# Transposes of an eight-core attention and mixture layer: from TensorE with evictions to transposing DMAs

**Trace summary.** One profiled execution on the slowest core, in us unless ns is written; L12 is line 12 of the kernel. 1 busy time (PEld: TensorE's weight loads), 2 busy tenths in 40 slices (PEclk: granted clock), 3 DMA queues, 4 the chain that ended last, 5 costly groups with the idle time before them and its releaser, 6 DMA issues.

```text
span 869.8 us, 15700 instructions; the slowest of 8 cores (859.8 to 869.8 us)
## 1 busy us (share of the span) xinstructions
PE 842.8 (97%) x5585; PEld 454.5 (52%) x5585; DVE 361.4 (42%) x845; ACT 343.9 (40%) x747; POOL 157.8 (18%) x218
## 2 busy tenths in 40 slices
PE   4999999999999999999999999999999999999993
PEld 1445555555555555555555554444545666655551
DVE  1121255455645545555555555465553000022245
ACT  0221354655556556555555555101122222223434
POOL 7000021121212212222121223002112000002224
PEclk9999999999999999999999999999999999999997
DMA  9999802241322404222340217938803900006225
GB/s 156 182 167 174 138 1 50 49 98 32 67 50 50 89 12 98 49 49 55 93 98 2 88 32 164 283 114 152 139 1 58 214 20 1 2 1 135 108 98 197
DMA packets 14483, 77.48 MB, mean 89 GB/s; under 512 B 1728, under 2 KB 2624, under 8 KB 7488
## 3 DMA queue, kind: packets, MB, share of 16 engines
q0 software_dynamic: 10224, 57.51, 36.2%
q1 hardware_dynamic: 4032, 18.63, 5.6%
q10 hardware_dynamic: 144, 0.26, 0.1%
HBM read 124.47 MB, written 9.44 MB: 154 GB/s over the span
## 4 chain that ended last, share of the span: by engine, by line
PE 92%; DMA 3%; issue 1%; POOL 1%; DVE 1%; ACT 1%; POOLq 0%; DVEq 0%; ACTq 0%
PE p L850 63%; PE no L850 12%; DMA ws_a<-wsp 3%; PE p L808 2%; PE no L808 2%; PE no L1091 1%; PE aw L1091 1%; PE tb L1032 1%; PE tb L1022 1%; PE no L1000 1%; PE aw L916 1%; PE tb L946 1%; PE st L893 1%; PE no L992 1%; PE aw L808 1%
## 5 line engine op out<-in xcount | busy, mean ns | idle before, releaser
L850 PE MATMUL p<-s_a,xfm_a 128*128 128x512 bf16 x1152 | 260.4, 379 | 0.0
L850 PEld LDWEIGHTS p<-s_a,xfm_a 128*128 128x128 bf16 x1152 | 111.2, 98 | 123.9
L850 PE MATMUL p<-x2fm_a,s_a 128*128 128x384 bf16 x512 | 87.5, 326 | 0.0
L850 PE MATMUL p<-s_a,ofm_a 128*128 128x512 bf16 x336 | 76.1, 379 | 0.0
L1664 POOL TENSOR_SCALAR dg_a<-cbs,psf_a 128x128 bf16<-128x128 bf16 x64 | 38.0, 603 | 181.4 <-DVE psf_a L1157 181.4
L1673 POOL TENSOR_TENSOR ng_a<-ng_a,gt_a 128x512 f32<-128x512 f32 x36 | 45.7, 1270 | 138.0 <-ACT gt_a L1373 138.0
L850 PE MATMUL p<-xfm_a,wq_a 128*128 128x384 bf16 x384 | 66.2, 326 | 0.0
L850 PEld LDWEIGHTS p<-x2fm_a,s_a 128*128 128x128 bf16 x512 | 48.4, 97 | 32.1 <-issue 0.6
L850 PE MATMUL p<-xfm_a,wk_a 128*128 128x384 bf16 x384 | 64.4, 326 | 0.0
L1203 DVE TENSOR_TENSOR okb_a<-no,rr_a 128x256 f32<-128x256 f32 x36 | 15.3, 424 | 105.6 <-ACT rr_a L1373 105.6
L850 PE MATMUL no<-s_a,ofm_a 128*128 128x512 bf16 x240 | 54.4, 379 | 0.0
(11 more groups left out here) (164 smaller groups left out, 1133.1 us busy)
## 6 DMA issues: line engine op xcount, KB each, us to landing
s_a<-w1p POOLq DMA_DIRECT2D x10, 1024.0 KB, 14.2
x_a<-x_main SPq DMA_DIRECT2D x9, 1024.0 KB, 14.3
s_a<-wvp POOLq DMA_DIRECT2D x8, 1024.0 KB, 18.0
s_a<-wgp POOLq DMA_DIRECT2D x8, 1024.0 KB, 12.2
s_a<-wop POOLq DMA_DIRECT2D x8, 1024.0 KB, 15.1
y<-x_a SPq DMA_DIRECT2D x16, 512.0 KB, 2.8
wq_a<-wqp POOLq DMA_DIRECT2D x4, 1024.0 KB, 8.5
wk_a<-wkp POOLq DMA_DIRECT2D x4, 1024.0 KB, 9.1
```

The lines of the kernel that those rows point to most:

```text
L850: m = t.matmul(P[u.key][:, 0:w], lhs(kk), rhs(kk), start=kk == 0, stop=kk == KC - 1)
```

**Old kernel.**

| | before |
|---|---|
| time, median of 3 | 871.2 us |
| profiled execution | 871.31 us, span of its slowest core 869.8 us |
| spans, role a / role b cores | 869.2 to 869.8 / 859.8 to 862.4 us |
| PE busy | 842.8 us (97%) |
| ACT, DVE, POOL busy | 343.9, 361.4, 157.8 us |
| SyncE's DMA queue (q1) | 18.63 MB, 5.6% of 16 engines |
| GpSimd's DMA queue (q0) | 57.51 MB, 36.2% |
| 128x128 transposes on PE: keys, exponentials, slots' weights, outputs, rows | 72, 72, 72, 144, 144 |

**Task.**

```
q, k, v, s, g = x@Wq, x@Wk, x@Wv, clip(x@Ws), x@Wg      # 16 heads, 64 slots a head
o = gated_slot_attention(q, k, v, s)                     # two linear scans, a softmax over slots between
o = o * rsqrt(mean(o*o) + eps) * g_norm_weight
o = o * (g * sigmoid(g))
x = layernorm(x + o @ Wo)
h = relu(x @ W1 + b1);  alpha = softmax(h @ W2 + b2)     # 8 experts of rank 64
x = layernorm(x + sum_k alpha_k * (x @ V_k^T) @ U_k^T)
```

**Change tried.** Every one of the five transposes becomes a transposing DMA from SBUF to SBUF, issued by SyncE; the matmuls, the PSUM bank's uses and the copies on ACT and DVE for them are gone. Buffers grow: ke from two to three, ot and scrb from one to two. q and k are stored so that a chunk's 256 key columns lie together. The gate is kept with its sign, and GpSimd multiplies it by the group norm's weight in a second 128x512 operation, where the copy of the turned outputs had applied the weight before. SyncE's program is in the order of the plan, with the loads of x1 and the stores of y in the same queue.

```diff
@@ plan, attention, iteration j @@
             if ai is not None:
-                self.use(("prep", j), "TB")
-                self.do("prep", j)
+                self.do("turn", j)
...
             if 0 <= j - 3 and j != NIT:
                 self.do("ot", j - 3)
+                self.do("oT", j - 3)
...
-            if has_c:
-                self.do("cT", j - 1, has_o)
-            if has_o:
-                self.do("oT", j - 3, j, has_c)
...
             if ai is not None:
                 self.do("soft 2", j)
+                self.do("cT", j)
@@ plan, output projection @@
-            if c:
-                self.unit(("o", c, 3), GEN, 0, 6)
-                self.turn(c - 1, 0)
-                self.unit(("o", c, 3), GEN, 6, 8)
-                self.turn(c - 1, 1)
-                self.unit(("o", c, 3), GEN, 14, 2)
-            else:
-                self.unit(("o", c, 3), GEN)
+            self.unit(("o", c, 3), GEN)
@@ GpSimd, gate @@
-            g.tensor_tensor(b, b, k.gt.ap(0, 512), ALU.mult).then_inc(sem["gated"], 1)
+            g.tensor_tensor(b, b, k.gt.ap(0, 512), ALU.mult).then_inc(sem["silu"], 1)
+            gp.wait_ge(sem["silu"], it + 1)
+            gp.wait_ge(sem["GN"], 16)
+            b4 = k.ng[it % 2].ap3(0, [[128, 4], [1, 128]])
+            g.tensor_tensor(b4, b4, k.gain.ap3(0, [[0, 4], [1, 128]]), ALU.mult).then_inc(sem["gated"], 1)
@@ SyncE @@
+        elif what == "turn":
...
+            if it >= 3:
+                aw = plan.uses[("aw", it - 1)]
+                sy.wait_ge(aw.filled, aw.n)
+            for p in range(2):
+                x = plan.uses[("k", grp, p, plan.tile_of(c))]
+                sy.wait_ge(x.drained, x.n)
+            y.dma_start_transpose(out=ke.ap3(0, [[128, 2], [1, 128]]),
+                                  in_=k.kq[grp % 2].ap(c * 256, 256)).then_inc(sem[f"KT{it % 3}"], 16)
+            sy.wait_ge(*k.e_all())
+            y.dma_start_transpose(out=ke.ap3(256, [[128, 2], [1, 128]]),
+                                  in_=k.em.ap(c * 1024 + grp * GW, 256)).then_inc(sem[f"ET{it % 3}"], 16)
+
+        elif what == "cT":
+            it = of[0]
+            sy.wait_ge(sem["weights_of_slots"], it + 1)
+            if it >= 2:
+                o = plan.uses[("out", it - 2)]
+                sy.wait_ge(o.filled, o.n)
+            y.dma_start_transpose(out=k.cT[it % 2].ap3(0, [[128, 2], [1, 128]]),
+                                  in_=k.cbf.ap(0, 256)).then_inc(sem[f"CT{it % 2}"], 16)
+
+        elif what == "oT":
...
+            sy.wait_ge(o.drained, o.n)
...
+            y.dma_start_transpose(out=k.ofm.ap3(grp * 4 * k.TM + c * 128, [[k.TM, 4], [1, 128]]),
+                                  in_=k.ot[it % 2].ap(0, 512)).then_inc(sem[f"OT{it % 2}"], 16)
+
+        elif what == "norm 1":
+            c = of[0]
+            for half, done in enumerate(("x2_low", "x2_high")):
+                sy.wait_ge(sem[done], c + 1)
...
+                y.dma_start_transpose(out=k.x2fm.ap3(half * 8 * k.TM + c * 128, [[k.TM, 8], [1, 128]]),
+                                      in_=k.scrb[c % 2].ap(half * 1024, 1024)).then_inc(sem[f"X2T{c}"], 16)
```

More of the change, by code:

```diff
@@ L374, in attention @@
                 self.state(j + 1, "prefix")
-            has_c, has_o = 0 <= j - 1 < NIT, 0 <= j - 3
-            if has_c or has_o:
-                self.use(("back", j), "TB")
-            if has_c:
-                self.do("cT", j - 1, has_o)
-            if has_o:
-                self.do("oT", j - 3, j, has_c)
             for name in posts:
@@ L389, in attention @@
                 self.do("soft 1", j)
[L390 to L393, removed]
             if ai is not None:
@@ L412, in attention @@
         self.do("ot", NIT - 1)
+        self.do("oT", NIT - 1)
         self.rot = 1
@@ L418, in attention @@
             self.do("post", name)
-        self.use(("back", NIT + 2), "TB")
-        self.do("oT", NIT - 1, NIT + 2, False)
-        self.do("of", NIT - 1, NIT + 2)
     def output_projection(self):
@@ L460, in output_projection @@
             self.panel(f"w{i}", HSLOT[i], ("o", NM - 1, i))
-    def turn(self, c, half):
-        self.use(("x2", c, half), "TB")
-        self.do("x2", c, half)
     def feed_forward(self):
@@ L491, in feed_forward @@
             hidden(0, et, t, GEN)
-            if i in (1, 2):
-                self.turn(NM - 1, i - 1)
             if i >= 1:
@@ L664, in __init__ @@
         self.psf = [small(f"psf{i}", 2, F32) for i in range(2)]
-        self.ngn = small("ngn", 1, F32)
         self.mx4 = small("mx4", 4, F32)
@@ L683, in __init__ @@
         self.cT = [small(f"cT{i}", 256, BF16) for i in range(2)]
-        self.ke = [small(f"ke{i}", 512, BF16) for i in range(2)]
+        self.ke = [small(f"ke{i}", 512, BF16) for i in range(3)]
         self.s1bd = [small(f"s1bd{i}", 256, BF16) for i in range(2)]
@@ L687, in __init__ @@
         self.dg = [small(f"dg{i}", 256, BF16) for i in range(2)]
-        self.ot = small("ot", 512, BF16)
+        self.ot = [small(f"ot{i}", 512, BF16) for i in range(2)]
+        self.gain = small("gain", 128, F32)
         off[0] = toff
         gc = max(len(range(g[0][0], g[-1][0] + g[-1][1], 128)) for g in role.groups)
-        self.scrb = tile("scrb", D, BF16, off[0])
+        self.scrb = [tile(f"scrb{i}", D, BF16, off[0] + i * D * 2) for i in range(2)]
         self.vx = [small(f"vx{i}", TM, BF16) for i in range(4)]
-        off[0] = max(off[0], toff + D * 2)
+        off[0] = max(off[0], toff + 2 * D * 2)
         self.asp = tile("asp", 384, F32, off[0])
@@ L707, in __init__ @@
         self.eps = sh.cfs.ap(2, 1)
-        self.gn = sh.cfs.ap(3, 1)
     def e_all(self):
@@ L720, in psp_there, with turned, c_there @@
         return u.drained, u.n
+    def turned(self, kind, it):
+        return self.sem[f"{kind}{it % 3}"], 16 * (it // 3 + 1)
     def o_there(self, it):
-        u = self.plan.uses[("back", it + 3)]
-        return u.drained, u.n
+        return self.sem[f"OT{it % 2}"], 16 * (it // 2 + 1)
+    def c_there(self, it):
+        return self.sem[f"CT{it % 2}"], 16 * (it // 2 + 1)
     def x2_there(self, c):
-        u = self.plan.uses[("x2", c, 1)]
-        return u.drained, u.n
+        return self.sem[f"X2T{c}"], 32
     def weights_of(self, name, k):
@@ L843, in tensor_program @@
                 elif name[0] == "h":
-                    pe.wait_ge(*k.x2_there(k.chunks(name[3])[-1]))
+                    for c in k.chunks(name[3]):
+                        pe.wait_ge(*k.x2_there(c))
                 elif name[0] == "vx":
-                    pe.wait_ge(*k.x2_there(k.chunks(name[1])[-1]))
+                    for c in k.chunks(name[1]):
+                        pe.wait_ge(*k.x2_there(c))
                 claim(u)
@@ L883, in tensor_program @@
             u = plan.uses[("state", it + 1)]
-            v, ke = plan.uses[("v", it)], plan.uses[("prep", it)]
+            v = plan.uses[("v", it)]
             pe.wait_ge(v.drained, v.n)
-            pe.wait_ge(ke.drained, ke.n)
+            pe.wait_ge(*k.turned("KT", it))
             pe.wait_ge(*k.e_all())
@@ L899, in tensor_program @@
                     m = t.matmul(P["ST"][64 * e:64 * e + 64, S1O + p * 64:S1O + p * 64 + 64],
-                                 k.ke[it % 2].ap(h * 64, 64), em.ap(c * 1024 + g * GW + h * 64, 64),
+                                 k.ke[it % 3].ap(h * 64, 64), em.ap(c * 1024 + g * GW + h * 64, 64),
                                  start=False, stop=True, skip_group_check=True)
@@ L915, in tensor_program @@
                     o = e * 512 + AOFF + p * 128
-                    m = t.matmul(P["AW"][:, o:o + 128], kq[g % 2].ap(p * TM + c * 128, 128, 64 * e, 64),
+                    m = t.matmul(P["AW"][:, o:o + 128], kq[g % 2].ap(c * 256 + p * 128, 128, 64 * e, 64),
                                  kq[g % 2].ap((2 + p) * TM + c * 128, 128, 64 * e, 64), start=True, stop=True)
@@ L923, in tensor_program @@
             u = plan.uses[("aw", of[0])]
-            cT, ke = plan.uses[("back", it + 1)], plan.uses[("prep", it)]
-            pe.wait_ge(cT.drained, cT.n)
-            pe.wait_ge(ke.drained, ke.n)
+            pe.wait_ge(*k.c_there(it))
+            pe.wait_ge(*k.turned("ET", it))
             if alone:
@@ L931, in tensor_program @@
                     o = e * 512 + WOFF + p * 128
-                    m = t.matmul(P["AW"][:, o:o + 128], k.ke[it % 2].ap(256 + p * 128, 128, 64 * e, 64),
+                    m = t.matmul(P["AW"][:, o:o + 128], k.ke[it % 3].ap(256 + p * 128, 128, 64 * e, 64),
                                  k.cT[it % 2].ap(p * 128, 128, 64 * e, 64), start=True, stop=True)
[L934 to L952, removed]
             m.then_inc(u.filled, 1)
@@ L984, in tensor_program @@
             before = it % NM > 0 or NPF
-            cT = plan.uses[("back", it + 1)]
             if before:
@@ L1001, in tensor_program @@
                              vr[it % 4].ap(h * VS, 128), start=h == 0 and not before, stop=h == 3)
```

(99 more changed lines are left out.)

**Forecast.** The prediction took TensorE, busy 97% of the span, to bound the kernel: 871.2 us less 28.7 of removed transposes plus 10 of waiting gives about 853 us, 8 in 10 between 840 and 873.

**After the run.** The edit cost 1.6% of the run time.

The changed kernel takes 885.28 us (median of 4 runs, 884.29 to 887.35) against 871.14 us: a ratio of 1.0164, interval 1.015 to 1.0179. It is slower by 14 us.

A forecast was written before the change was run, and what follows sets the result against it.

The forecast's parts named there:

- TensorE bounds the kernel, and its transposes cost 28.7 us: TensorE, 97% busy: ten transposes in each of 36 iterations, about 20.5 us, plus 144 for normalised rows, about 8.2 us.
- Within the loop they have room: Loop's four DMAs per iteration: slots' weights stand at 309.3, used near 321; keys and exponentials have at least as long.
- The outputs behind x1, 10 us: After the last gate unit: transposes of outputs 33 to 35 queue behind six x1 loads; 10 us of waiting.
- GpSimd's second multiplication: On GpSimd, idle four fifths of the time: the multiplication ends long before the outputs need it.
- The way to the other side: Loop: small transposes slow beside 1 MB panels, 12.3 us of queue per iteration against 11.2, about 911 us; slower 0.18.

**Why the prediction was wrong.**

The forecast was 853 us, between 840 and 873: 28.7 us of TensorE's transposes gone and 10 us of waiting added. The kernel took 885.3.

The main cause of the slowdown is contention: a transposing DMA is cut into packets of 256 B that take turns, one for one, with the packets of other loads on the same 16 DMA engines, so one that lands in 2.3 us alone took up to 17.9 us beside 1 MB weight loads. TensorE then stands still at four places, at the first keys, the last slots' weights, the last outputs and the rows, and runs at a lower clock behind each. On the slowest core that is 32.4 us of waits and 8.6 us of slow clock against 28.7 us of transposes removed. With the loads beside the transposes taken out, the changed kernel took 855.5 us, and the kernel before, cut alike, 871.3: with most of the contention gone the same change is a gain of 15.8 us.

**TensorE bounds the kernel, and its transposes cost 28.7 us: right.** The loop's last gate unit ended at 526.4 us instead of 534.9, in spite of the stalls before it, and with the loads out of the way 15.8 us came off and 11.8 us of the missing 12.9 were seen as waits and slow clock.

**"Within the loop they have room": this is the step that failed.** It said that a transpose issued by SyncE has about 12 us or more until its result is used, and so costs TensorE nothing. (The use that it put near 321 us stood at 324.6.) The room was reckoned, but not the time of a transpose beside a panel of weights. The first keys had 12.0 us of room, took 17.9 to land and held TensorE for 6.0; slots' weights took over 12 us twice in the loop, once with 11.7 us of room; the last ones, at the loop's end, had only 7.1 us (530.2 to 537.4) and took 15.4, for an 8.5 us wait. Keys and slots' weights together cost 16.4 us of waits and 4.9 of slow clock where the forecast had nothing. With the panels loaded in packets of 2 KB instead of 8 KB, the first keys' wait and the last weights' fell to none and 0.7 us, though other waits then grew and the kernel took 890.2. The Trainium skill, in "DMA: Bandwidth & Descriptors", section "Queues, rings and completion order", says that each engine goes round its queues one packet at a time; the trace agrees, with 135 packets of 256 B passing beside 122 of 8 KB in 5 us. The Trainium skill counts several descriptors to a packet there; here a turn moved a single 256 B row.

**The outputs behind x1, 10 us: the size was right by luck, the mechanism was not.** The last three outputs' transposes stand in SyncE's queue behind six loads of x1, the layer's input, 1 MB each, and the forecast let the first unit of chunk 6 wait for them. The wait was 8.9 us, with 1.8 of slow clock. But it was an earlier unit that waited: output 35 could not be written before output 33 had been turned, since there are two buffers. Nor is the queue's order enough to explain it: with x1 in ScalarE's queue output 33 still took 33.6 us to land (32.6 behind x1), the outputs' wait fell to 3.0 us, the one before it rose from 8.5 to 13.2, and the time stayed at 884.9 us.

**What was left out.** The rows' transposes met the first panels of the feed-forward part and the load of U; the first ones landed after 29 us and more, ScalarE and GpSimd waited for their buffers, VectorE for ScalarE, and TensorE stood 3.9 us, with 1.9 of slow clock behind it. Lower clock after waits, 8.6 us in all, was not reckoned at all. GpSimd's second multiplication, said to end long before it is needed, does hold ScalarE at the last two gates, which follow each other closely, for 2.1 us of TensorE's time; without it that wait went, and the time was 885.2 us, because TensorE then waited longer for the outputs (12.7 us). 2.9 us more at the end of the kernel, behind the last computed row, were not looked into.

**The waits are not a sum to be taken off one by one.** The outputs' transposes and the rows' land at times that the loads set. Three edits that removed or moved an earlier wait, x1 in another queue, no second multiplication and smaller panel packets, ended at 884.9, 885.2 and 890.2 us.

**The way to the other side**, a chance of 0.18 to be slower, had the right ingredient, slow transposes beside panels, but priced it as a steady 12.3 us of the queue in each iteration, for 911 us. Alone, a transpose lands 2.3 us after issue and four of them take 4.8 us of SyncE's time in an iteration of 11 us; the loss comes in a few bursts.

**What to carry to other kernels.**

When work moves from a busy engine to DMAs, price the transfer in the company in which it will run: count its packets for each DMA engine and multiply by the duration of the packets beside it, and look for every burst of loads that falls between issue and use. As an estimate this comes out low: for the last slots' weights 256 packets on 16 engines beside packets of 635 ns make 10 us, with the 2.3 us of a landing alone 12.5, and 15.4 were measured. An order of the queue that puts small, urgent transfers first was not enough here, since other queues share the engines: the last slots' weights were issued ahead of x1 and landed late all the same. Where several waits stand in front of the same burst, removing one only moves the waiting to the next.

**What the runs showed of the hardware.**

- A transposing DMA from SBUF to SBUF moves 256 B packets of about 21 ns. With nothing else in flight 3,376 of them passed in 5 us, 173 GB/s, with SyncE taking about 1.28 us to issue each DMA of 256 KB; in the densest 2 us 2,104 passed, 269 GB/s. x1 alone moved 263 packets of 8 KB in 5 us, 431 GB/s. The Trainium skill, in "Advanced Engine Details and Errata", section "X-Bar Transpose (TRN2)", expects 350 to 400 GB/s and calls it as fast as a regular DMA. The trace of core 0 does not agree: no stretch of 1 or 2 us of transposes reached that, with 284 GB/s in the densest 1 us.
- Each transpose takes SyncE about 1.2 us to issue, and while loads hold the engines the issue itself can take far longer: up to 18.9 us for the outputs, behind x1 in the same queue, and 32.7 us for the rows.
- Waits of 3.9 to 8.9 us on TensorE were followed each time by a unit at a lower clock, 5.3 to 6.5 us instead of 3.62, with a mean granted clock of 0.54 to 0.68 of full over these stretches.
